# First attention: the row of maxima from a first score product instead of a pass of its own, and the probabilities' leading part copied from their 32-bit form

### What does this kernel compute?

```python
def _L0_xattn_ref(latents, context, Wq, Wk, Wv, Wo):
    ...
    hidden = jnp.concatenate([context, latents], axis=1)
    q = (latents @ Wq.T).reshape(b, q_len, H, HD)
    k = (hidden @ Wk.T).reshape(b, s_len, KV, HD)
    v = (hidden @ Wv.T).reshape(b, s_len, KV, HD)
    ...
    scores = jnp.einsum('bkgqd,bksd->bkgqs', q, k) * scale
    attn = jax.nn.softmax(scores.astype(jnp.float32), axis=-1).astype(q.dtype)
    out = jnp.einsum('bkgqs,bksd->bkgqd', attn, v)
    ...
    return out @ Wo.T

x = x + jnp.tanh(g_xattn[0]) * _L0_xattn_ref(_layernorm(x, axis=-1), ctx_4096, ...)
...
```

### What does the change do?

The pass `top_scores`, its banks, the turning, the copy and the DMA of the row go. The score product is split: `scores_first` makes the product of the leading parts of a chunk, into four banks instead of two, while the group before is still at work; `scores_last` adds the two other products, and the row of maxima through row 96 of the second one. Between them VectorE (`column_tops`) takes the maximum over the four banks, turns it in 32x32 blocks, reduces, gathers four partition quarters, reduces and turns it back into `qT`. ScalarE reads a bank once for the 32-bit exponential and copies the fp16 leading part from that result in SBUF. All engines go by groups instead of steps, the context chunks are 128, 119 and 128 rows wide, and four slots at either end are unrolled instead of two.

```diff
-                qT = sb("b_qT", [HD + 1, 2, 2, H, Q], F16)
-                nmax = sb("b_nmax", [Q, H], F16)
-                nrow = sb("b_nrow", [H // 2, 2, Q], F16)
+                qT = sb("b_qT", [P, 2, 2, H, Q], F16)
+                upper = sb("b_upper", [P, G * Q], F16)
+                upper_t = sb("b_upper_t", [P, G * Q], F16)
+                tops = sb("b_tops", [P, 4, G * Q // 32], F16)
+                neg_top = sb("b_neg_top", [32, G * Q // 32, 1], F16)
                 ex = sb("b_exp", [P, 2, G * Q], F32)
                 pT = sb("b_probT", [P, 4, 2, G * Q], F16)
...
-                mx_ps = pb("b_mx_ps", [P, 2, HALF], F32)
-                s_ps = pb("b_s_ps", [P, 2, HALF], F32)
+                s_ps = pb("b_s_ps", [P, 4, HALF], F32)
...
+                BETWEEN = (4, 3, 3, 2, 5, 19)
+                PARTS_BETWEEN = (1, 1, 0, 0, 1, 3)
...
+                SPLITS = ((), (0, 1, 2), (3, 4, 5), (6, 7))
...
-                    def load_row(p, b, half):
-                        sp.wait_ge(turn_free, rows_turn(b, half) + 1)
-                        sp.dma_start(qT[HD:HD + 1, p, 0, half * H // 2:(half + 1) * H // 2, :],
-                                     nrow[:, half, :]).then_inc(row_loaded[half], 16)
...
                         act.wait_ge(scored, n + 1)
                         wait(act, p_lo, n - 1)
-                        act.activation(ex[0:m, i % 2, :], s_ps[0:m, i % 2, 0:G * Q], ACT.Exp).then_inc(exped, 1)
+                        act.activation(ex[0:m, i % 2, :], s_ps[0:m, c, 0:G * Q], ACT.Exp).then_inc(exped, 1)
                         wait(act, pv, n - 3)
-                        act.activation(pT[0:m, c, 0, :], s_ps[0:m, i % 2, 0:G * Q], ACT.Exp).then_inc(exped, 1)
+                        act.wait_ge(exped, 2 * n + 1)
+                        act.activation(pT[0:m, c, 0, :], ex[0:m, i % 2, :], ACT.Copy).then_inc(exped, 1)
 
...
+                        for g in range(KV):
+                            if g == 0:
+                                block_high(p, b, 5)
+                            if g == 2 and inside(b + 1, B):
+                                block_high(1 - p, b + 1, 2)
+                            for c in range(4):
+                                exponent(b, 4 * g + c)
+                            for n in wo_chunks(WO_LOAD, b, g):
+                                wo_load(n)
+                            if g:
+                                out_high(b, g - 1)
+                            elif inside(b - 1, B):
+                                out_high(b - 1, 3)
+                            if g % 2 == 1 and inside(b + 1, B):
+                                block_high(1 - p, b + 1, (1, 4)[g // 2])
+                            if inside(b + 2, B):
+                                for k in SPLITS[g]:
+                                    split_piece(p, b + 2, k)
+                            if g % 2 == 0 and inside(b + 1, B):
+                                block_high(1 - p, b + 1, (0, 3)[g // 2])
+                            for n in wo_chunks(WO_SPLIT, b, g):
+                                wo_high(n)
+
+                    run_slots(act, slot, B, ENDS)
...
-                    def top(b, t):
-                        dve.wait_ge(top_scored, H // 2 * b + t + 1)
-                        dve.tensor_reduce(nmax[:, 2 * t:2 * t + 2], mx_ps[0:Q, :, 0:SA], AX.X, ALU.max,
+                    def column_tops(p, b, g):
+
+
+                        n = KV * b + g
+                        at = TOP_STEPS * n
+                        dve.wait_ge(begun, 4 * n + 2)
+                        dve.tensor_reduce(upper[:, :], s_ps[:, 0:2, 0:G * Q].rearrange("p c q -> p q c"), AX.X, ALU.max
+                                          ).then_inc(topped, 1)
+                        for c in (2, 3):
+                            dve.wait_ge(begun, 4 * n + c + 1)
+                            dve.wait_ge(topped, at + c - 1)
+                            dve.tensor_tensor(upper[:, :], s_ps[:, c, 0:G * Q], upper[:, :], ALU.max).then_inc(topped, 1)
+                        dve.wait_ge(topped, at + 3)
+                        dve.transpose(upper_t[:, :], upper[:, :]).then_inc(topped, 1)
+                        dve.wait_ge(topped, at + 4)
+                        dve.tensor_reduce(tops[:, 0, :], upper_t[:, :].rearrange("p (b j) -> p b j", j=32), AX.X, ALU.max
+                                          ).then_inc(topped, 1)
+                        dve.wait_ge(topped, at + 5)
+                        for i in range(1, 4):
+                            dve.tensor_copy(tops[0:32, i, :], tops[32 * i:32 * i + 32, 0, :]).then_inc(topped, 1)
+                        dve.wait_ge(topped, at + 8)
+                        dve.tensor_reduce(neg_top[:, :, 0], tops[0:32, :, :].rearrange("p i b -> p b i"), AX.X, ALU.max,
                                           negate=True).then_inc(topped, 1)
+                        dve.wait_ge(topped, at + 9)
+                        dve.transpose(qT[HD:P, p, 0, g * G:(g + 1) * G, :].rearrange("p h q -> p (h q)").rearrange(
+                                      "p (b j) -> p b j", j=32), neg_top[:, :, :].to_broadcast([32, G * Q // 32, 32])).then_inc(row_ready, 1)
...
+                        for g in range(KV):
+                            if g == 0:
+                                block_low(p, b, 5)
+                            if g == 2 and inside(b + 1, B):
+                                block_low(1 - p, b + 1, 2)
+                            if g < KV - 1:
+                                column_tops(p, b, g + 1)
+                            elif inside(b + 1, B):
+                                column_tops(1 - p, b + 1, 0)
+                            if g % 2 == 1 and inside(b + 1, B):
+                                block_low(1 - p, b + 1, (1, 4)[g // 2])
+                            out_scaled(b, g)
+                            if g % 2 == 0 and inside(b + 1, B):
+                                block_low(1 - p, b + 1, (0, 3)[g // 2])
+                            for n in wo_chunks(WO_SPLIT, b, g):
+                                wo_low(n)
+
...
-                    def top_scores(j, p, b, t):
-                        if t == 0:
+                    def scores_first(j, p, b, i):
+
+
+                        n = STEPS * b + i
+                        g, c = divmod(i, 4)
+                        a = KEYS[c][0]
+                        if i == 0:
                             pe.wait_ge(kv_hi, kv_count(b, 2))
                             pe.wait_ge(qk_loaded[p], 64 * (j + 1))
-                        wait(pe, topped, H // 2 * b + t)
-                        for i in range(2):
-                            h = 2 * t + i
-                            last = mm(mx_ps[0:Q, i, 0:SA], qT[0:HD, p, 0, h, :], kT[0:HD, p, 0, h // G, 0:SA],
-                                      start=True, stop=True)
-                        last.then_inc(top_scored, 1)
-
...
-                    def scores(j, p, b, i):
-                        n = STEPS * b + i
+                        wait(pe, exped, 2 * (n - 4) + 1)
+                        mm(s_ps[:, c, 0:G * Q], kT[0:HD, p, 0, g, a:a + P], qT[0:HD, p, 0, g * G:(g + 1) * G, :],
+                           start=True, stop=True, skip_group_check=True).then_inc(begun, 1)
+
+                    def scores_last(p, b, i):
                         g, c = divmod(i, 4)
-                        a, m = KEYS[c]
+                        a = KEYS[c][0]
                         if i == 0:
                             pe.wait_ge(kv_lo, kv_count(b, 2))
                             pe.wait_ge(ones_ready, 2)
-                            pe.wait_ge(row_loaded[0], 16 * (b + 1))
-                        if i == STEPS // 2:
-                            pe.wait_ge(row_loaded[1], 16 * (b + 1))
-                        wait(pe, exped, 2 * (n - 1))
-                        for x, (u, w) in enumerate(PASSES):
-                            e = HD + 1 if x == 0 else HD
-                            last = mm(s_ps[0:m, i % 2, 0:G * Q], kT[0:e, p, w, g, a:a + m],
-                                      qT[0:e, p, u, g * G:(g + 1) * G, :], start=(x == 0), stop=(x == 2))
-                        last.then_inc(scored, 1)
+                        if c == 0:
+                            pe.wait_ge(row_ready, KV * b + g + 1)
+                        mm(s_ps[:, c, 0:G * Q], kT[0:HD, p, 0, g, a:a + P], qT[0:HD, p, 1, g * G:(g + 1) * G, :],
+                           start=False, stop=False, skip_group_check=True)
+                        mm(s_ps[:, c, 0:G * Q], kT[0:HD + 1, p, 1, g, a:a + P], qT[0:HD + 1, p, 0, g * G:(g + 1) * G, :],
+                           start=False, stop=True, skip_group_check=True).then_inc(scored, 1)
...
+                        for g in range(KV):
+                            def next_first(c):
+                                if g < KV - 1:
+                                    scores_first(j, p, b, 4 * g + 4 + c)
+                                elif inside(b + 1, B):
```

(180 more changed lines are left out.)

### What does the profiler show before the change?

The page is one execution under the profiler, slowest core; times in us unless marked ns, Lnnn a source line. Parts: engine busy times, 40 slices in busy tenths (PEclk is TensorE's granted clock), DMA queues, the critical chain, the costliest instruction groups (busy, mean ns, idle before and its releaser), DMA issues.

```text
span 1977.8 us, 37366 instructions
## 1 busy us (share of the span) xinstructions
PE 1943.9 (98%) x13920; PEld 1287.3 (65%) x13934; DVE 1037.3 (52%) x2012; ACT 740.9 (37%) x1560; POOL 725.7 (37%) x719
## 2 busy tenths in 40 slices
PE   8999999999999999999999999999999999999998
PEld 3488888885666665666666655757666676666665
DVE  5655555634555555555555664444434346555654
ACT  5421111223555555555555661111111224434341
POOL 0000000212566656555565550110101246666662
PEclk9999999999999999999999999999999999999999
DMA  7435445533222222333222444433334485665661
GB/s 239 145 103 156 127 122 138 132 99 72 68 67 69 68 66 68 73 88 93 66 66 69 115 119 141 117 105 112 114 106 117 147 279 174 204 207 191 216 211 42
DMA packets 342542, 242.71 MB, mean 123 GB/s; under 512 B 273230, under 2 KB 310094, under 8 KB 337964
## 3 DMA queue, kind: packets, MB, share of 16 engines
q1 hardware_dynamic: 315324, 228.76, 40.5%
q10 hardware_dynamic: 27120, 12.60, 2.4%
HBM read 177.01 MB, written 57.94 MB: 119 GB/s over the span
## 4 chain that ended last, share of the span: by engine, by line
PE 88%; DVE 2%; ACT 2%; DMA 1%; issue 0%; POOL 0%; SPq 0%; DVEq 0%; ACTq 0%
PE a_pr L751 14%; PE b_kv_ps L1165 9%; PE b_kv_ps L1169 9%; PE c_x_ps L1637 9%; PE d_f_ps L2078 9%; PE b_s_ps L1206 8%; PE b_o_ps L1221 7%; PE c_t_ps L1658 7%; PE d_a_ps L1863 3%; PE a_pr L747 3%; PE b_mx_ps L1181 3%; PE c_f_ps L1690 2%; PE d_s_ps L1831 2%; DMA t_scratch<-c_tT 1%; DVE d_y3T L2033 1%; PE c_x_ps L1232 1%
## 5 line engine op out<-in xcount | busy, mean ns | idle before, releaser
L965 POOL TENSOR_TENSOR b_probT<-b_exp,b_probT 128x448 f16<-128x448 f32 (+2 forms) x256 | 265.3, 1038 | 297.1 <-ACT b_probT L1029 297.0
L503 POOL TENSOR_TENSOR cT<-ctx_raw,cT 128x375 f16<-128x375 f32 x256 | 223.3, 893 | 131.8 <-ACT cT L498 130.8
L751 PE MATMUL a_pr<-a_yT,proj_q_p 128*128 128x256 f16 x2016 | 221.2, 273 | 0.0
L751 PEld LDWEIGHTS a_pr<-a_yT,proj_q_p 128*128 128x128 f16 x2016 | 197.2, 98 | 23.6
L1169 PE MATMUL b_kv_ps<-wkv_p,cT 128*128 128x384 f16 (+1 forms) x1152 | 210.6, 325 | 0.0
L1099 DVE TENSOR_REDUCE b_nmax<-b_mx_ps 112x2 f16<-112x974 f32 x128 | 149.6, 1169 | 109.6 <-PE b_mx_ps L1181 109.5
L1165 PE MATMUL b_kv_ps<-cT,wkv_p 128*128 128x375 f16 x1152 | 198.8, 323 | 0.0
L1206 PE MATMUL b_s_ps<-b_qT,b_kT 96*128 96x448 f16 (+5 forms) x768 | 190.6, 356 | 2.2 <-DMA b_qT<-b_nrow 2.2
L1221 PE MATMUL b_o_ps<-b_probT,b_v 128*128 128x448 f16 (+5 forms) x768 | 187.3, 351 | 0.0
L1027 ACT ACTIVATE b_exp<-b_s_ps 128x448 f32<-128x448 f32 (+2 forms) x256 | 137.6, 538 | 129.7 <-PE b_s_ps L1206 124.4
L2078 PE MATMUL d_f_ps<-wo_early,d_y3T 128*112 128x512 f16 x768 | 176.2, 383 | 0.0
(11 more groups left out here) (211 smaller groups left out, 2772.1 us busy)
## 6 DMA issues: line engine op xcount, KB each, us to landing
ctx_raw<-in_ctx_t SPq DMA_DIRECT2D x32, 1500.0 KB, 7.8
d_cn_raw<-in_ctx_nat SPq DMA_DIRECT2D x32, 512.0 KB
b_qT<-qk_scratch SPq DMA_DIRECT2D x32, 336.0 KB, 4.4
o_scratch<-b_o SPq DMA_DIRECT2D x128, 84.0 KB, 2.0
qk_scratch<-a_heads SPq DMA_DIRECT2D x70, 144.0 KB, 2.2
d_cn_raw<-in_ctx_nat SPq DMA_DIRECT2D x16, 476.0 KB
x_scratch<-c_x SPq DMA_DIRECT2D x14, 512.5 KB, 3.5
tiles_in<-in_x SPq DMA_DIRECT2D x14, 512.0 KB, 4.6
```

What stands on the lines that cost most here:

```text
L503: pool.tensor_tensor(cT[:, p, 1, k, 0:S], ctx_raw[:, k, :], cT[:, p, 0, k, 0:S], ALU.subtract).then_inc(split_lo, 1)
L751: last = mm(pr[:, n % PR, 0:GT * P], w[:, b, k, at * P:(at + 1) * P], yT[:, g % 2, a, k, :], start=(x == 0 and k == 0), stop=(x == 2 and k ...
L965: pool.tensor_tensor(pT[0:m, c, 1, :], ex[0:m, i % 2, :], pT[0:m, c, 0, :], ALU.subtract).then_inc(p_lo, 1)
```

### How fast was the old version?

| | before |
|---|---|
| time, median of 3 (lowest to highest) | 1979.31 us (1977.76 to 1980.17) |
| span of the profiled execution | 1977.8 us |
| PE / PEld busy share | 98% / 65% |
| VectorE / ScalarE / GpSimd busy share | 52% / 37% / 37% |
| TensorE's share of the chain that ended last | 88% |
| first attention's scores, from the first to the last instruction | about 468 to 1182 us |

### What happened to the run time?

The edit saved 0.6% of the run time.

| | before | after |
|---|---|---|
| time, median (lowest to highest) | 1979.74 us (1977.76 to 1981.88) | 1968.23 us (1965.23 to 1968.72) |
| ratio after / before | | 0.994, 95% interval 0.9928 to 0.9951 |
| span of the profiled execution | 1977.8 us | 1963.4 us |
| PE / VectorE busy share | 98% / 52% | 97% / 65% |

A forecast was written before the change was run, and what follows sets the result against it. The prediction took TensorE as the limit: 1979.3 us less 55 for the removed maximum pass and turns, plus 21 for ScalarE's readouts and the end, gives 1945 us, 8 times in 10 between 1926 and 1970.

The forecast's parts named there:

- What bounds the kernel: Where the change acts, TensorE is busy all 320 us, so a removed matmul is removed time unless another chain becomes longer.
- The removed pass of score products for the maxima: On TensorE, the maximum pass of 128 pairs at 0.41 us, 52 us, goes; with 32 small turns some 55 us.
- VectorE's chain for the maxima: On VectorE, 5.3 us per group, starting about 3.1 us in and ending near 9, hidden except at the last batch.
- The small operations: In VectorE's work on a group's maxima, the small ones beside the reduction and five 448-column operations: near 1 us.
- Exponential, copy, remainder: On ScalarE and GpSimd, some 3.0 us; ScalarE's projected-block readouts lose 0.5 us in two groups of four, 32 times, 16 us.
- The last batch and the splitting of the output weights: Near the kernel's end, the last batch and the weight splitting may cost 5 us more.
- The sum: Whole kernel: 1979.3 - 55 + 21 = 1945 us.
- The strongest way to the other side: VectorE's chain misses its slack; TensorE waits 1.5 us in each of 64 groups, 96 us, ending at 2020; chance of slower 0.11.
- The leading part copied from SBUF: On ScalarE, exponential and copy now follow each other, at about 0.57 us each, within the chain of some 3.0 us.

### Why the prediction missed

The change gained 11.5 us of the 34 forecast, and 1968 us lies near the upper end of the stated range of 1926 to 1970. The main cause is that three small copies per group on VectorE waited for GpSimd's instructions, so that the row of maxima came late: with those copies written as reductions the kernel takes 1941.1 us, 27 less.

**What bounds the kernel.** That TensorE is the limit before, and that a removed matmul is removed time, was right. Leaving the maxima out altogether, with TensorE's work as in the changed kernel, gave 1928.3 us, 52 less than before.

**The removed pass of score products for the maxima: 55 us.** Right, a little low. By the starts in the trace of before, its matmuls and the small turns held TensorE for 3.64 us of a slot of 45.37 (one slot of four groups for each batch), which is 58 us in 16 batches; a turn took 0.14 us, where the sum had some 0.09. Without waits on VectorE the slot took 42.13 us, 3.24 less, and that still holds some 0.7 us of another wait (below).

**VectorE's chain for the maxima: 5.3 us a group, ending a good 1 us before TensorE wants the row.** This is the step that failed, by its term for the small operations, and it is the main cause of the small gain. The operations of 448 columns took 0.62 to 0.65 us and the first reduction 1.09, as forecast from the rows of before. The small operations, put at near 1 us together, took 1.81 on average: a last small reduction 0.235, and three copies of 32x14 elements at 0.526 each. In batches 5 to 11 the chain took 6.8 to 7.1 us in three groups of four, and the row came 0.06 to 0.2 us before the product that took it. The copies were slow because they waited for GpSimd: 0.166 us on average when GpSimd was idle at their start, 0.76 when it was not, up to 2.67. In three groups of four they ran beside GpSimd's remainders of the context. The row then came late for TensorE, and so did the key and value remainders behind it in VectorE's order. With the same three copies written as reductions over one element, 0.156 us each, the chain took 5.5 to 5.8 us and ended 1.5 to 1.6 us before TensorE took the row, so the rest of this step stands (its 3.1 and 5.3 us add up to 8.4, not near 9; measured were 8.8 to 9.3). The slot fell from 44.1 to 42.13 us and the time from 1968.2 to 1941.1 us. With the copies kept and GpSimd's context remainders cut to one column it was 1941.5. Set against the kernel before as it ran beside each, 27 and 24 us come back, as much as the 23 that the forecast was short of or more. That the total then lands within 4 us of the predicted 1945 is in part luck, since the errors of the other three terms nearly cancel: 58 for 55, 11 for 16 and 12 for 5 (below).

The Trainium skill states the rule, in its page "SBUF — State Buffer", section "Who interferes with whom": VectorE copies can enter a mode that uses the port pair shared with GpSimd, and contend; reductions on this chip never do. The trace agrees (copies 164 to 2669 ns, reductions 155 to 159 beside the same GpSimd work). The forecast put the small operations at near 1 us without a row for them, which would have held with GpSimd idle (0.235 and three times 0.166), and asked of the other engines only what they wait for by semaphores.

**Exponential, copy, remainder: 0.5 us lost in the two groups of four in which ScalarE first reads out a projected block, 16 us.** Half right. With VectorE's waits gone, the third group, in which ScalarE reads out a key block first, takes 10.94 us against 10.36; the first, in which it reads out a value block, takes 10.36, so nothing is lost there; the last group loses 0.12. That is 0.7 us per batch, near 11 us in all. The trace shows where it arises in the third group: the key block takes two instructions, 0.98 us from the first to the end of the second, the first exponential follows them, and the first product with the values starts 3.62 us into the group, against 3.13 in the second group (batch 7). Moving the readouts behind the first exponential did not give this back, as the second exponential then stood behind them: the time rose by 5.3 us. No run took the readout out of the way, and what the last group loses is open.

**The last batch and the splitting of the output weights: 5 us.** Too little. The last three slots, the final one to the start of its fourth group, took 46.7, 46.6 and 33.5 us, and without maxima 42.4, 42.3 and 28.7: 13 us. With the copies as reductions they still took 45.0, 45.6 and 34.7, 12 us over, nearly all that separates that kernel (1941.1) from the one without maxima (1928.3). In these batches VectorE also splits the output weights, 1.2 us each from two operands in SBUF, and with the copies as reductions all 11 of GpSimd's probability remainders that took over 1.1 us ran beside such a split. No run took these apart, so the share of each is argued.

**The sum.** 40 us lie between the changed kernel and the one without maxima: about 25 in the first 13 batches, where the difference between copies and reductions is the whole of it, and 13 in the last three, where the reductions give back 1.5. Against the 11.5 gained, this is where the forecast gain went.

**The strongest way to the other side** was named rightly, as VectorE's chain missing its slack, with 1.5 us per group. It happened, to a third of that in the steady part: 2.0 us per slot of four groups, against 6.

**The leading part copied from SBUF** was priced as a cost on ScalarE only. It is also a gain: with the second exponential read from the bank again, the next group's first products waited 64 times for the bank, 19.5 us in TensorE's wait list, and the kernel took 1979.0 us, the time of before. With VectorE's copies waiting as they did, the new maxima gain nothing measurable without it; ScalarE's copy without the new maxima was not tried, nor the second exponential together with VectorE's reductions.

### What carries over to other kernels?

When work moves to VectorE, look at what GpSimd runs beside it, and not only at the semaphores: a copy from SBUF to SBUF can cost several GpSimd instructions (up to 2.67 us here) instead of its own 0.17 us, and in a serial chain all of that is latency. Where such a copy is small, write it as a reduction over one element, which kept its 0.156 us here; a line whose mean is far over its minimum (526 against 164 ns) is the sign to look for. And when products are begun ahead into a bank, count how early the last reader lets go of it.

### What did the runs show of the hardware?

One waiting copy can sit through several GpSimd instructions, not only the one that runs when it starts. In the changed kernel one copy began at 712.92 us beside an instruction that ended at 713.38, and ended after the next, at 714.26; of the 116 copies that began beside a GpSimd instruction, 87 passed the end of one, 28 of two, and one of four before they ended. That one, the longest, 2.67 us, meets four GpSimd instructions of 0.84 to 1.04 us, of which each starts some 0.04 us before the one ahead ends. The section of the Trainium skill named above ("SBUF — State Buffer") has the loser of the shared pair blocked until the instruction that holds it is done; here, beside GpSimd instructions back to back, the wait was longer, and the measurement decides.

The slow probability remainders on GpSimd point to the other direction as well, though no run took the splits away. In the kernel with the reductions such a remainder runs from 1027 ns up, median 1034, and reaches 3645 where two of VectorE's splits of the output weights (1.2 us each) run beside it:

```profile
L942 POOL TENSOR_TENSOR b_probT<-b_exp,b_probT x256: 1027/1034/3645, 463.8 to 1143.9; 128x448 f16<-128x448 f32 x128
```
